# One loop for blocks of 256 rows and one for blocks of 128, with several waits and loads moved

### What is the reference?

```python
# x: 2 batches x 1024 tokens x 512, f32
xn = layernorm(x)
out = x + attention(xn) + ffn(xn)
# attention: 16 heads; an index branch (16 heads of 128, relu, weighted sum) gives a
# score for every query and key; only the 128 best keys of a query (and causal ones) stay:
idx_scores = einsum('bqh,bhqk->bqk', iw, relu(einsum('bqhd,bkd->bhqk', iq, ik)))
_, top_idx = top_k(where(causal, idx_scores, -inf), 128)
# ffn: 8 experts, 2 per token, 512 -> 1792 -> 512
h = silu(ragged_dot(x_sorted, w1, group_sizes)) * ragged_dot(x_sorted, w3, group_sizes)
out_sorted = ragged_dot(h, w2, group_sizes)
```

### What does the change do?

- The FFN loop with three blocks in its body becomes two loops on TensorE, ScalarE, VectorE and SyncE: one whose body is one block of 256 rows (15 iterations, and the last block behind it), and one whose body is one block of 128 rows (6 iterations, and the last block behind it). The numbers of blocks stay; all of 256 rows run first. GpSimd's loop is not changed.
- VectorE makes 12 of the 14 wide masks within the last block, the other two and two copies behind it.
- In the second batch's index loop SyncE loads the next head's weights before it waits for a scatter, and then it waits for the scatter of the head before.
- VectorE waits for the residual (xo) ahead of its first use, behind the split of two heads.
- The raw weights of attention's first head get an area of their own and are loaded ahead of the barrier behind the FFN.

```diff
-GROUP = (2, 2, 1)
+GROUP = (2, 1)
...
-            with pe.Fori(0, GROUPS) as it:
-                for j in range(len(GROUP)):
-                    products(it, j, False)
-            for j in range(TAIL):
-                products(GROUPS, j, j == TAIL - 1)
+            with pe.Fori(0, NPAIR - 1) as it:
+                products(it, 0, False)
+            products(NPAIR - 1, 0, False)
+            with pe.Fori(0, NSINGLE - 1) as it:
+                products(it, 1, False)
+            products(NSINGLE - 1, 1, True)
...
+                for u in range(2):
+                    next_head(0, u)
+                if b == B - 1:
+                    sp.wait_ge(row_sc[0].sem, row_sc[0].at(1))
+                    token_rows(1, 0)
+                with sp.Fori(1, PAIRS - 1) as hp:
                     for u in range(2):
-                        sp.wait_ge(wi_lo_ok.sem, wi_lo_ok.at(b * H + hp * 2 + u))
-                        sp.dma_start(wi_raw[:, u], io["wi"][hp * 2 + u + 2]).then_inc(wi_in[u].sem, wi_in[u].step)
+                        next_head(hp, u)
                         if b == B - 1:
-                            sp.wait_ge(row_sc[u].sem, row_sc[u].at(hp * 2 + 1))
-                            sp.dma_start(rows[:, u, :], xn_d[hp * 2 + u + 2]).then_inc(row_in[u].sem, row_in[u].step)
+                            sp.wait_ge(row_sc[1 - u].sem, row_sc[1 - u].at((hp - 1 + u) * 2 + 1))
+                            token_rows(hp + u, 1 - u)
...
-            barrier(sp, 4)
             first_weights()
+            barrier(sp, 4)
...
+                    if last and m == 2:
+                        dve.wait_ge(taken_ok.sem, taken_ok.at(topk_at(B - 1, ROUNDS - 1, NT - 1)))
+                    if last:
+                        end_best(n // (NT - 1), n % (NT - 1) + 1)
...
-                dve.wait_ge(xo_in.sem, xo_in.at(b))
                 for h in range(H):
...
+                        if t == 0:
+                            dve.wait_ge(xo_in.sem, xo_in.at(b))
```

More of the change, by code:

```diff
@@ L98, in split_group @@
     return b * PAIRS * each + NPR + hp * each + u * (NT0 + NPR + NT1)
-GROUP = (2, 2, 1)
-GROUP_TILES = sum(GROUP)
-GROUPS = NSINGLE
-TAIL = NPAIR - 2 * NSINGLE
+GROUP = (2, 1)
 def block_number(it, j):
-    return it * len(GROUP) + j
+    return it if j == 0 else NPAIR + it
 def first_tile(it, j):
-    return it * GROUP_TILES + sum(GROUP[:j])
+    return it * 2 if j == 0 else 2 * NPAIR + it
 def topk_at(bt, k, i):
@@ L122, in following @@
 def following(it, j):
-    return (it, j + 1) if j + 1 < len(GROUP) else (it + 1, 0)
+    return (0, 1) if j == 0 and isinstance(it, int) and it == NPAIR - 1 else (it + 1, j)
 class Ev:
@@ L271, in build @@
         cursor[0] = REST
-        wh_raw = place("wh_raw", [P, 640])
-        wp_raw = place("wp_raw", [P, KQ, P])
         wh = pair("wh", [P, 640])
@@ L289, in build @@
         oT = place("oT", [P, 2, 512])
+        ATTENDED = cursor[0]
         cursor[0] = HEADS
@@ L299, in build @@
         g_b = place("g_b", [P, NT, D])
-        assert cursor[0] <= nc.sbuf_base + SLAB
+        MIXED = cursor[0]
         cursor[0] = REST
@@ L314, in build @@
         we = place("we", [P, NWR, 3 * D])
+        assert max(ATTENDED, MIXED) <= cursor[0]
+        wh_raw = place("wh_raw", [P, 640])
+        wp_raw = place("wp_raw", [P, KQ, P])
         assert cursor[0] <= nc.sbuf_base + SLAB
@@ L407, in build @@
         taken_ok = ev("taken_ok", "dve", B * (NT - 1))
-        mask_ok = ev("mask_ok", "dve")
         sh_read = ev("sh_read", "dve", 3)
@@ L508, in block_owner @@
             def block_owner(it, j):
-                n = it * 2 + j if j < 2 else it + NPAIR
+                n = block_number(it, j)
                 cell = owner[0:1, n:n + 1] if isinstance(n, int) else owner[0:1, bass.ds(n, 1)]
@@ L516, in block_rows @@
                 if GROUP[j] == 2:
-                    sp.dma_start(xe[:], xs_pair[it * 2 + j]).then_inc(xe_in.sem, xe_in.step)
+                    sp.dma_start(xe[:], xs_pair[it]).then_inc(xe_in.sem, xe_in.step)
                 else:
@@ L561, in _, with token_rows, next_head @@
                     sp.dma_start(plain(there[b]), plain(part)).then_inc(kept_out.sem, kept_out.step)
+                def token_rows(hp, u):
+                    sp.dma_start(rows[:, u, :], xn_d[hp * 2 + u]).then_inc(row_in[u].sem, row_in[u].step)
+                def next_head(hp, u):
+                    sp.wait_ge(wi_lo_ok.sem, wi_lo_ok.at(b * H + hp * 2 + u))
+                    sp.dma_start(wi_raw[:, u], io["wi"][hp * 2 + u + 2]).then_inc(wi_in[u].sem, wi_in[u].step)
                 if b == B - 1:
                     for u in range(2):
-                        sp.dma_start(rows[:, u, :], xn_d[u]).then_inc(row_in[u].sem, row_in[u].step)
-                with sp.Fori(0, PAIRS - 1) as hp:
+                        token_rows(0, u)
+                for u in range(2):
[4 more added lines that the diff above has]
+                with sp.Fori(1, PAIRS - 1) as hp:
                     for u in range(2):
-                        sp.wait_ge(wi_lo_ok.sem, wi_lo_ok.at(b * H + hp * 2 + u))
-                        sp.dma_start(wi_raw[:, u], io["wi"][hp * 2 + u + 2]).then_inc(wi_in[u].sem, wi_in[u].step)
+                        next_head(hp, u)
                         if b == B - 1:
-                            sp.wait_ge(row_sc[u].sem, row_sc[u].at(hp * 2 + 1))
-                            sp.dma_start(rows[:, u, :], xn_d[hp * 2 + u + 2]).then_inc(row_in[u].sem, row_in[u].step)
+                            sp.wait_ge(row_sc[1 - u].sem, row_sc[1 - u].at((hp - 1 + u) * 2 + 1))
+                            token_rows(hp + u, 1 - u)
+                if b == B - 1:
+                    sp.wait_ge(row_sc[1].sem, row_sc[1].at((PAIRS - 2) * 2 + 1))
+                    token_rows(PAIRS - 1, 1)
                 sp.wait_ge(kept_out.sem, kept_out.at((b + 1) * len(kept) - 1))
@@ L583, in _ @@
             block_loads(0, 0, expert, range(NWR, KM), False)
-            for j in range(1, len(GROUP)):
-                block_loads(0, j, block_owner(0, j), range(KM), False)
-            with sp.Fori(1, GROUPS) as it:
-                for j in range(len(GROUP)):
-                    block_loads(it, j, block_owner(it, j), range(KM), False)
-            for j in range(TAIL):
-                block_loads(GROUPS, j, block_owner(GROUPS, j), range(KM), j == TAIL - 1)
+            with sp.Fori(1, NPAIR - 1) as it:
+                block_loads(it, 0, block_owner(it, 0), range(KM), False)
+            block_loads(NPAIR - 1, 0, block_owner(NPAIR - 1, 0), range(KM), False)
+            with sp.Fori(0, NSINGLE - 1) as it:
+                block_loads(it, 1, block_owner(it, 1), range(KM), False)
+            block_loads(NSINGLE - 1, 1, block_owner(NSINGLE - 1, 1), range(KM), True)
+            first_weights()
             barrier(sp, 4)
-            first_weights()
             for b in range(B):
@@ L789, in block_out @@
                     act.wait_ge(ye_ok.sem, ye_ok.at(k))
-                    act.dma_start(ys_pair[it * 2 + j], ye[:]).then_inc(ye_out.sem, ye_out.step)
+                    act.dma_start(ys_pair[it], ye[:]).then_inc(ye_out.sem, ye_out.step)
                 else:
@@ L825, in _ @@
                 inner(0, 0, m)
[L826 to L830, removed]
+            with act.Fori(0, NPAIR - 1) as it:
+                chunks(it, 0, False)
+            chunks(NPAIR - 1, 0, False)
+            with act.Fori(0, NSINGLE - 1) as it:
+                chunks(it, 1, False)
+            chunks(NSINGLE - 1, 1, True)
             act.wait_ge(ye_out.sem, ye_out.at(NBLK - 1))
@@ L1071, in take, with end_best @@
                 dve.match_replace(a, m8[:, bt, i, :], a, TAKEN).then_inc(taken_ok.sem, taken_ok.step)
[L1073 to L1081, removed]
+            def end_best(bt, i):
+                a = scores_of[bt][:, OFF[i]:OFF[i + 1]]
+                dve.tensor_scalar(a, a, TAKEN, MASKED, ALU.not_equal, ALU.mult)
             def up_lo(c, r, q):
@@ L1240, in chunks @@
                     n = m - 2
-                    best = (n // (NT - 1), it * 2 + j, n % (NT - 1) + 1) if GROUP[j] == 2 else None
+                    best = (n // (NT - 1), it, n % (NT - 1) + 1) if j == 0 else None
                     chunk(*here, best, ahead)
@@ L1255, in _ @@
                 chunk(0, 0, m, None, (0, 0, m + 2))
[L1256 to L1260, removed]
+            with dve.Fori(0, NPAIR - 1) as it:
+                chunks(it, 0, False)
+            chunks(NPAIR - 1, 0, False)
+            with dve.Fori(0, NSINGLE - 1) as it:
+                chunks(it, 1, False)
+            chunks(NSINGLE - 1, 1, True)
+            for i in range(NT - 2, NT):
+                end_best(B - 1, i)
             for bt in range(B):
-                end_best(bt)
+                dve.tensor_copy(scores_of[bt][:, 0:P], causal[:])
             barrier(dve, 4)
```

### What does the profiler show before the change?

How to read it: one execution, slowest core, us unless ns; L and a number is a source line. 1 busy time by engine, 2 the same in 40 slices (tenths; PEclk the granted TensorE clock), 3 DMA queues, 4 the chain that set the end, 5 groups by cost and what they waited for, 6 DMA issues and landing times.

```text
span 3435.8 us, 59196 instructions
## 1 busy us (share of the span) xinstructions
PE 3117.3 (91%) x18918; PEld 2767.8 (81%) x18918; DVE 2160.2 (63%) x4128; ACT 1676.0 (49%) x3245; POOL 1496.5 (44%) x1129
## 2 busy tenths in 40 slices
PE   5797467789999999999999997999997999999989
PEld 5586456679898989898989996888886778888867
DVE  4697565667676758585858685655564456555644
ACT  3454233455555555555555554555554235555542
POOL 4453344545454545545555543333333433333334
PEclk8898689999999999999999999999999999999999
DMA  5201211276565655656565630000002610000024
GB/s 210 93 18 48 94 46 57 89 259 220 188 214 187 213 194 201 208 194 207 193 215 193 229 140 33 25 27 29 25 29 88 227 48 22 31 25 29 25 89 171
DMA packets 114619, 415.48 MB, mean 121 GB/s; under 512 B 12544, under 2 KB 19712, under 8 KB 112256
## 3 DMA queue, kind: packets, MB, share of 16 engines
q1 hardware_dynamic: 97616, 365.00, 30.7%
q0 software_dynamic: 6848, 29.36, 2.2%
q10 hardware_dynamic: 9968, 18.62, 1.5%
HBM read 346.34 MB, written 66.58 MB: 120 GB/s over the span
## 4 chain that ended last, share of the span: by engine, by line
PE 78%; DVE 7%; issue 6%; DMA 4%; ACT 3%; POOL 1%; SPq 1%; ACTq 0%; DVEq 0%; POOLq 0%
PE banks L473 25%; PE banks L474 24%; PE banks L475 24%; PE banks L1780 3%; DMA wi_raw<-in_wi 1%; DMA xs_d<-rows,slot_now 1%; DVE acc L1185 1%; ACT banks L740 1%; DMA xo<-in_x 1%; POOL iy L1464 1%; PE banks L1670 1%; DVE probs L1323 0%; DVE turned L1172 0%; DVE turned L1173 0%; DVE scaled L1171 0%
## 5 line engine op out<-in xcount | busy, mean ns | idle before, releaser
L1514 POOL TENSOR_TENSOR wdn_lo<-we,wdn_hi 128x512 fp32r<-128x512 f32 x322 | 678.5, 2107 | 682.2 <-ACT wdn_hi L781 682.2
L473 PE MATMUL banks<-xeT_hi,wgu_hi 128*128 (+1 forms) x2576 | 726.3, 282 | 35.6 <-issue 30.9
L475 PE MATMUL banks<-xeT_hi,wgu_lo 128*128 (+1 forms) x2576 | 727.5, 282 | 0.0
L474 PE MATMUL banks<-xeT_lo,wgu_hi 128*128 (+1 forms) x2576 | 727.5, 282 | 0.0
L1526 POOL TENSOR_SCALAR probs<-probs,rinv 128x128 f32<-128x128 f32 (+6 forms) x224 | 349.0, 1565 | 713.7 <-DVE rinv L1329 713.7
L473 PEld LDWEIGHTS banks<-xeT_hi,wgu_hi 128*128 128x128 f32 x2576 | 498.4, 193 | 47.7 <-issue 29.2
L474 PEld LDWEIGHTS banks<-xeT_lo,wgu_hi 128*128 128x128 f32 x2576 | 498.4, 193 | 24.1 <-issue 13.2
L475 PEld LDWEIGHTS banks<-xeT_hi,wgu_lo 128*128 128x128 f32 x2576 | 498.6, 194 | 0.0
L1085 DVE TENSOR_TENSOR wgu_lo<-we,wgu_hi 128x1024 fp32r<-128x1024 f32 x322 | 392.4, 1219 | 6.0 <-ACT wgu_hi L769 5.8
L769 ACT ACTIVATE wgu_hi<-we 128x1024 fp32r<-128x1024 f32 x322 | 338.9, 1053 | 7.5 <-POOLq L468 7.5
L774 ACT ACTIVATE sg<-banks 128x256 f32<-128x256 f32 (+1 forms) x322 | 112.8, 350 | 466.6 <-PE banks L475 465.5
(11 more groups left out here) (265 smaller groups left out, 7719.2 us busy)
## 6 DMA issues: line engine op xcount, KB each, us to landing
we<-in_we SPq DMA_DIRECT2D x322, 768.0 KB, 4.3
oT_d<-oT SPq DMA_DIRECT2D x64, 256.0 KB, 2.0
oT_raw<-oT_d SPq DMA_DIRECT2D x32, 512.0 KB, 3.3
wh_raw<-in_wh SPq DMA_DIRECT2D x32, 320.0 KB, 2.8
xs_d<-zero SPq DMA_DIRECT2D x16, 512.0 KB, 5.4
xe<-xs_d SPq DMA_DIRECT2D x16, 512.0 KB, 6.8
ys_d<-ye ACTq DMA_DIRECT2D x16, 512.0 KB, 4.5
ow_raw<-in_ow SPq DMA_DIRECT2D x32, 256.0 KB, 3.6
```

What stands on the lines that cost most here:

```text
L473: pe.matmul(out, left[0], right[0], start=start, stop=False, skip_group_check=True)
L474: pe.matmul(out, left[0], right[1], start=False, stop=False, skip_group_check=True)
L475: return pe.matmul(out, left[1], right[0], start=False, stop=stop, skip_group_check=True)
L1514: pool.tensor_tensor(wdn[1][:, q, :], we[:, m % NWR, 2 * D:], plain(wdn[0][:, q, :]), ALU.subtract).then_inc(wdnlo_ok.sem, wdnlo_ok.step)
```

### How long did it take before?

| what | us |
|---|---|
| median of 3 runs | 3438.43 (3434.6 to 3442.64) |
| profiled execution: its time | 3437.88 |
| profiled execution: its span | 3435.8 |
| FFN, from its first row transpose to the last block's output | 699.7 to 2063.7 |
| a block of 128 rows, from output to output | 49.9 |
| index loop, first batch: two heads | 21.7 |
| index loop, second batch: one head | 17.1 |
| TensorE idle at the starts of the two output projections, until oTr_lo | 33.9 in 2 waits |
| TensorE idle after the FFN, until wh_lo | 14.4 |
| TensorE idle in the FFN, ended by nothing that the profile shows ("issue") | 30.9 in 12 waits |

### What was expected?

TensorE was taken to bound the FFN, save where the loop jumps back. Terms of 49 + 8 + 78 + 21 + 7 = 163 us off 3438 gave 3275, taken as 3278 us, range 3256 to 3312.

### Did it help?

The edit saved 4.0% of the run time.

The kernel after takes 3302.27 us (median of 4 runs, 3300.07 to 3303.39), before 3438.38 us: a ratio of 0.9603, 95% interval 0.9586 to 0.962. The spans of the two profiled executions differ by 135.7 us (3435.8 and 3300.1). The forecast was 3278 us with a range of 3256 to 3312.

The account below looks back on a forecast made before the run.

Parts of the forecast that it names:

- Jumps of the FFN loop: FFN loop: both new bodies stay resident, their 19 jumps cost next to nothing; 6 x 8.2 = 49 us go.
- the body of attention: Attention's loop: its body of about 800 matmuls turns with only 4 packets fetched, so smaller FFN bodies should stay resident.
- Fewer changes between block sizes: FFN: VectorE's key search reaches into the first chunks of 128-row blocks; six fewer such changes give some 8 us.
- The index loop: Second index loop: weights load a head earlier, a head takes 11.5 us instead of 17.1; 14 x 5.6 = 78 us.
- The output projections: Output projections: TensorE has two heads of matmuls to do while the residual lands; about 21 us for two batches.
- Early weights and masks: Behind the FFN: early weights and masks take about 7 of the 14.4 us there.

### Why was the prediction right in direction and in its largest terms, and where it missed?

The kernel became 136 us faster, mainly because of two things: in the second index loop the next head's weights no longer queue behind a scatter (81.7 us with this part alone, 79.3 in the trace), and TensorE's FFN loop bodies are small enough not to be fetched again at each jump (47.1 us with the two loops alone, 46.0 in the trace). These two parts, each put alone into the kernel before, gave 128.8 us together. The forecast summed to 163 us. Term by term:

**Jumps of the FFN loop, forecast 49 us, measured some 48.** The forecast took the first block in the body to be 8.2 us longer because its instructions are fetched anew, and both new bodies to stay resident. The reading was right: before, each of 6 jumps left TensorE idle twice (30.9 us in 12 waits) and its clock at 0.50 for a few microseconds. With two loops there are 19 jumps and no such stretch, and the page's instruction packets fall from 118 to 36. With three or two blocks of 256 rows in TensorE's body, and nothing else of the kernel after changed, the kernel took 3328.1 and 3338.5 us instead of 3302.3, with 95 and 97 packets and the two idle stretches at each jump. The price was right too: the blocks of 256 rows behind a jump took 68.0 us on average, and the one in the same place between its neighbours but without a jump took 60.0. So a jump cost 8.0 us, and six cost 48. In TensorE's larger bodies put into the kernel after, it cost 6.8 (three blocks) and 6.6 us (two).

The Trainium skill, page "Runtime: NRT & Kernel Launch", section "Instruction fetch mechanics", says that instructions are fetched ahead in sequence in blocks of 16 KiB, and that a taken branch whose target isn't in the current two-page window forces a fetch before execution can go on. The trace agrees on the block: 95 packets carried 1.56 MB in the FFN before, 16.4 KB each. It does not bear out a window of two such blocks, 512 instructions by the same section: a body of 428 matmuls, 856 instructions with their weight loads, was not fetched anew. The same page of the Trainium skill also gives TensorE's store as 2048 instructions; the measurement puts the useful limit lower: 764 matmuls, which are 1528 instructions with their weight loads, were fetched anew at the jump.

**A step that failed in its numbers: the body of attention.** The forecast argued that a body of "about 800 matmuls" shows no fetches and that the new ones would therefore stay. That body holds 402; a window with two iterations had been taken for one. That the conclusion held was luck: the new bodies, 428 and 382, happen to be about as small. Two experiments that leaned on the 800, bodies of 856 and 764 matmuls, were both expected to be free and both cost.

**Fewer changes between block sizes, forecast 8 us, measured none: a step that failed.** The forecast held that VectorE's key search reached into the blocks of 128 rows and made them longer. The FFN became 46 us shorter, 2 less than the jumps alone had cost, so the new order of blocks gave nothing. Blocks of 128 rows went from 49.9 to 49.0 us, but most blocks of 256 now take 60.5, where before those without a jump took 59.9 to 60.0. Part of this is how blocks are told apart: the next block's row transposes and first products are done within the block before, and one of 256 rows that is followed by one of 128 takes 59.6 us and not 60.5. Those 0.9 us are as much as the blocks of 128 lost when others of 128 came to follow them, so these rows leave no time to put down to the search, though no run took the search out. Why a block of 256 takes 60.5 us behind another of 256 and 60.0 behind one of 128 is not shown.

**The index loop, forecast 78 us, measured 79.3.** The forecast took the load of weights behind the scatter for the chain, and that was right: with the loads in the new order alone the kernel took 3357.3 us, 81.7 less. The size owes something to luck. A head came down from 17.1 to 10.9 us, as in the first batch's loop, and not to the 11.5 that allowed for GpSimd's scatters; but 13 heads had waited for weights (91.2 us in all) and not 14, and 13 x 6.2 is nearly 14 x 5.6. What waits are left in that loop are of at most 2.1 us.

**The output projections, forecast 21 us, measured 3.7: the largest miss.** The forecast let TensorE work on two heads while the residual lands, and took for granted that what comes next would then be ready. In the first projection it isn't: 6.3 MB of activations for the next batch and the 2 MB residual are issued first, and DMA runs at a share of 0.99 from 2517 to 2545 us. Head 2's rows came 16 us after their issue, where 3.3 us is the median of such loads, and the gathered rows that VectorE needs next came later still. The early splits only moved the wait: TensorE's 21.1 us in one piece became 7.8 us for split weights and 14.7 us for head 2's split. With the residual's wait put back the kernel took 3305.3 us, just 3.1 more. With the reload of activations issued behind head 8's split instead, the projection fell from 108.6 to 94.3 us and the kernel to 3285.9. In the second projection, without a reload, the moved wait gave 6.5 us, still less than the 10 or so put down: VectorE stood 7.8 us for gathered rows there.

**Early weights and masks, forecast 7 us, measured 6.8 in the stretch behind the FFN, but not all by them.** TensorE's wait there went from 14.4 to 6.1 us. With the two loops alone it was already 10.4, and the stretch 2.2 us shorter, so only the rest, some 4 us, is left for the weights and masks. Neither was put in alone, and why the loops shortened the wait is not shown.

So of the 27 us too many 17 lie in the projections, 10 in the block changes and 1 in the jumps, and the index loop gave 1 more.

### What carries over to other kernels?

Look for idle stretches that nothing releases just behind a loop's jump, and count the instruction packets of the stage: where they grow with the iterations, make the body of that engine smaller, even if the loop then jumps three times as often. Here TensorE's bodies of up to 428 matmuls were free and those of 764 and more were not. Count the body's instructions in the program and not from a window of guessed length. Before a wait is moved, ask what the freed engine will want next, and whether its data stand in the same DMA backlog: of the 21 us forecast, 3.7 came, and issuing a reload later that is needed only behind the stage was worth 16.3.

### What did the runs show of the hardware that was not expected?

- In the FFN the jump of a body of 764 matmuls or more left TensorE idle once or twice, 0.8 to 3.7 us each time. Loops of 428 matmuls or fewer jumped without a visible gap, in DMA traffic of 199 to 235 GB/s. Each jump of a large body brought 10 to 15 packets on the instruction queue, the more the larger the body.
- The price of such a jump differed by the blocks that it fell in. In blocks of 256 rows the granted clock was back from 0.50 after about 10 us, and a jump cost 5 to 9 us in all. In blocks of 128 rows, with two such jumps put there, it stayed at 0.50 (1.2 GHz) for about 150 us each time in the one trace, while TensorE did 4.3 matmuls per us as against 7.9 at 1.00 (2.4 GHz); the four executions took 64 to 143 us more than with the small body. Why it returned when it did is not shown.
- The first 2 MB residual load took 16.8 us beside the reload, the second 8.6 us without it.
